# A depthwise convolution's taps multiplied into the ternary weights of the product ahead of it

## The chip, the cores and the metric

The kernel runs on one core of one Trainium2 chip. A core has TensorE (matrix products and transposes into PSUM banks), VectorE, ScalarE, GpSimd and SyncE (SP), each with its own instruction stream; semaphores order them. The metric is the device time of one execution in microseconds (us), the median of several runs.

## The reference, cut to what matters

Two layers of gated cross-attention and feed-forward over x (8 batches, 56 tokens, 128 channels) and a context (8 x 1500 x 128). The change touches the second layer's feed-forward, a quantised block with a convolution over tokens between its two products:

```python
def bit_linear(x, w):            # act_quant: rows to int8 steps; weight_quant: -1, 0, 1 times one scale
    xq = x + stop_gradient(act_quant(x) - x)
    wq = w + stop_gradient(weight_quant(w) - w)
    return einsum('bsd,hd->bsh', xq, wq)

h = bit_linear(x, w1)                                       # 128 -> 512
h = depthwise_conv1d(h.transpose(0, 2, 1), conv_w, conv_b)  # 3 taps, padding 1 at each batch's ends
h = silu(h.transpose(0, 2, 1))
return bit_linear(h, w2)                                    # 512 -> 128
...
x = x + tanh(g_xattn[1]) * _L1_xattn_ref(ctx_1024, ctx_1024, _layernorm(x), ...)
x = x + tanh(g_ffn[1]) * _L1_ffn_ref(_layernorm(x), ...)
```

## The kernel before, in words

Each engine has its own block of code, and the order of its work is written out by hand; there is no scheduler. The 448 tokens (8 batches x 56) are held as 4 tiles of 112. From 282 us on the kernel computes the second layer.

**Attention in pairs.** Batches go in four pairs p = 0 to 3. For each pair TensorE makes scores (pair_scores, L776), VectorE the row maximum (L1463), ScalarE the exponentials (L1069), TensorE transposes the probabilities in three blocks of four (L870), ScalarE copies them out (L1131), TensorE multiplies with the context (L878, 48 instructions), VectorE scales the result (pair_output, L1472), and TensorE and ScalarE transpose it (transpose_c, L794; evac_c, L1074). Banks of the small transposes are handed out in turn by the list TURNS. All four scores are made one pair ahead.

**Two halves.** Pairs 0 and 1 make the first half of the tokens (hf = 0), pairs 2 and 3 the second. Of each half: output_projection (L799), bias by half_y (L1080), half_to_tokens (L806), then VectorE adds it to x (L1408), normalises (L1165 to L1178, with a root on GpSimd, L1513 and L1515) and quantises (quantise_x, L1415 to L1425); xq_transposes (L812) and evac_xq (L1084) turn the quantised rows. In the old order the first half's projection sits in the middle of pair 2's values and its token transposes behind them; xq_transposes(0) comes after pair 3.

**The feed-forward of a half.** hidden_products (L819): four chunks c of 128 hidden channels, two of them to a bank; the left side is the ternary weights la("fw1") made by ternary (L1376 to L1378), the right side 224 columns of x_T. taps_and_silu on ScalarE copies each bank into hconv (L1095), rows with a margin of one token on either side, and scales the first tap with the convolution's bias (L1101); VectorE's convolution(hf) adds the second and third (L1434, L1435); ScalarE's silu follows chunk by chunk (L1090). hidden_to_tokens (L830) transposes, hidden_scales (L1442 to L1448) finds each token's scale, round_hidden (L1114) and clip_hidden (L1453) quantise, hq_transposes (L839) and evac_hq (L1121) turn back, output_products (L849) multiply and add_output (L1458) adds to x; SP stores the half (L359). keep_warm(n, bank) (L369) issues n products of ones whose result is not read: 30 before the first hidden_to_tokens, 24 before the second. Its instructions, and every fp32 product, show as two rows each.

## Time and profile before

| | us |
|---|---|
| median of 3 runs | 346.83 (346.38 to 347.06) |
| the profiled execution | 346.34 |
| its span, first to last instruction | 344.4 |
| TensorE busy | 317.4 (92%) |
| VectorE busy | 234.1 (68%) |
| ScalarE busy | 216.3 (63%) |
| GpSimd busy | 125.5 (36%) |
| mean granted TensorE clock | 0.997 of full |

Busy shares are averages over the whole span, and the change moves only its last 41 us. There a chain of waits tells more: it goes back from the last instruction, at each step to what released it. PE is TensorE, PEld its weight load, DVE VectorE, ACT ScalarE, POOL GpSimd, SPq SP's DMA issues; L12 is line 12 of the kernel. A row of the windows reads: stretch, its length, then busy us and instructions of PE, PEld, DVE, ACT and POOL, then TensorE's granted clock (1.00 is 2.4 GHz, 0.50 is 1.2 GHz), the DMA engines' busy share, and GB/s. The length of a merged row includes the tail of its last instruction, and PE's rows overlap by that tail. Tiles go by the tensor in which they lie: w_sb is also hconv and the rounded hidden rows, bank and banks are the high and low four PSUM banks, late the late weights.

### The profile page before, as it was taken

What the parts mean: (1) busy time and instruction counts of PE and PEld (TensorE: products, weight loads), DVE (VectorE), ACT (ScalarE), POOL (GpSimd) and SP (SyncE); (2) the same over time, 40 slices, a digit from 0 to 9 for tenths busy, and PEclk for the clock granted to TensorE, in tenths of its full rate; (3) what the DMA queues carried; (4) which work ended last, traced back from release to release, by engine and by line L of the source; (5) the groups of instructions that cost most, each with busy time, mean ns of one, the idle gap of its engine ahead of it and who ended that gap; (6) DMA issues with size and microseconds to landing.
All of it is one profiled execution on the core that took longest, in us unless ns stands there. A gap on an engine that the chain in (4) does not pass through costs nothing.

```text
span 344.4 us, 8347 instructions
## 1 busy us (share of the span) xinstructions
PE 317.4 (92%) x3366; PEld 254.9 (74%) x3366; DVE 234.1 (68%) x441; ACT 216.3 (63%) x339; POOL 125.5 (36%) x133
## 2 busy tenths in 40 slices
PE   7797999999999999999999988899988888998994
PEld 6466878878887887888877866878776755667883
DVE  6678667758857858677488282379999835434964
ACT  3544777577567676775665387778767655344564
POOL 6798647239355262262300073026453010001100
PEclk9999999999999999999999999999999999999998
DMA  7199926949739669389385492910000000000001
GB/s 233 46 224 240 255 77 159 252 90 226 210 111 221 142 160 235 80 191 229 99 202 128 155 282 80 253 34 2 1 0 0 2 0 2 0 3 3 0 2 27
DMA packets 15242, 40.10 MB, mean 116 GB/s; under 512 B 3978, under 2 KB 8202, under 8 KB 15204
## 3 DMA queue, kind: packets, MB, share of 16 engines
q1 hardware_dynamic: 13588, 35.16, 41.3%
q0 software_dynamic: 1328, 4.00, 4.8%
q8 instruction: 27, 0.44, 0.6%
q10 hardware_dynamic: 288, 0.41, 0.4%
q14 instruction: 11, 0.09, 0.1%
HBM read 18.13 MB, written 0.23 MB: 53 GB/s over the span
## 4 chain that ended last, share of the span: by engine, by line
PE 65%; DVE 21%; ACT 6%; issue 4%; POOL 2%; DVEq 0%; ACTq 0%; POOLq 0%
PE bank L428 11%; PE bank L505 10%; PE banks L481 9%; DVE rowmax L1246 8%; PE bank L415 5%; PE bank L404 5%; PE banks L776 2%; DVE h_lo L1331 2%; ACT probs L984 2%; PE bank L878 2%; PE bank L730 2%; PE bank L409 1%; PE bank L436 1%; PE banks L404 1%; PE bank L731 1%
## 5 line engine op out<-in xcount | busy, mean ns | idle before, releaser
L1246 DVE TENSOR_REDUCE rowmax<-bank 128x1 f32<-128x500 f32 x168 | 108.8, 676 | 26.0 <-PE bank L505 24.1
L984 ACT ACTIVATE probs<-banks 125x896 f32<-125x896 f32 x96 | 85.0, 917 | 34.6 <-PE bank L428 21.4
L505 PE MATMUL bank<-k_hi,qd_hi 128*128 128x500 f32 x168 | 69.6, 451 | 5.8 <-DVE rowmax L1246 2.5
L481 PE MATMUL banks<-q_st,k_st 97*125 97x224 f32 x384 | 59.3, 283 | 1.4 <-ACT probs L984 1.0
L481 PEld LDWEIGHTS banks<-q_st,k_st 97*125 97x125 f32 x384 | 52.5, 188 | 9.0 <-ACT probs L984 4.3
L505 PEld LDWEIGHTS bank<-k_hi,qd_hi 128*128 128x128 f32 x168 | 29.6, 189 | 19.0 <-DVE rowmax L1246 11.9
L428 PE MATMUL bank<-probs,v_aug 125*18 125x112 f32 x1536 | 41.5, 260 | 1.0 <-ACT probs L984 1.0
L428 PEld LDWEIGHTS bank<-probs,v_aug 125*18 125x18 f32 x1536 | 35.4, 98 | 8.7 <-ACT probs L984 5.8
L1562 POOL CAST k_hi<-k_f 128x500 fp32r<-128x500 f32 x21 | 12.6, 602 | 71.7 <-ACT k_f L916 66.7
L1625 POOL TENSOR_TENSOR w_lo<-w_sb,w_hi 128x512 fp32r<-128x512 f32 x16 | 22.6, 1427 | 28.9 <-DVE w_hi L1277 28.5
L1549 POOL TENSOR_TENSOR k_lo<-k_f,k_hi 128x500 fp32r<-128x500 f32 x24 | 30.0, 1254 | 4.2 <-ACT k_f L916 1.1
L1331 DVE TENSOR_TENSOR h_lo<-h_f,h_hi 128x448 fp32r<-128x448 f32 x32 | 27.6, 885 | 2.7 <-ACT h_f L1044 2.1
L415 PEld LDWEIGHTS bank<-early,ctx_T 128*125 128x125 f32 x168 | 21.1, 186 | 2.1 <-ACT v_aug L933 1.3
L1041 ACT ACTIVATE h_hi<-banks,late 128x448 fp32r<-128x448 f32 x24 | 15.3, 636 | 11.4 <-PE banks L710 10.8
L415 PE MATMUL bank<-early,ctx_T 128*125 128x128 f32 x168 | 22.1, 274 | 0.0
L1044 ACT ACTIVATE h_f<-banks,late 128x448 f32<-128x448 f32 x32 | 20.2, 630 | 0.3 <-PE banks L710 0.3
L933 ACT ACTIVATE v_aug<-bank 125x512 f32<-125x512 f32 x21 | 12.7, 603 | 9.5 <-PE bank L415 9.5
L404 PE MATMUL bank<-ctx_T,early 128*128 128x500 f32 x36 | 18.4, 593 | 0.0
L924 ACT ACTIVATE ctx_T<-bank 128x500 f32<-128x500 f32 x18 | 10.6, 591 | 11.4 <-PE bank L409 11.4
L1209 DVE COPY o_cur<-bank 128x224 f32<-128x224 f32 x8 | 3.1, 392 | 20.0 <-PE bank L428 20.0
L916 ACT ACTIVATE k_f<-bank,early 128x500 f32<-128x500 f32 x18 | 12.2, 678 | 6.7 <-PE bank L404 6.7
L730 PE MATMUL bank<-h_hi,w_hi 128*128 128x448 f32 x32 | 13.1, 410 | 2.2 <-DVE chosen_y L1351 2.2
(254 smaller groups left out, 550.1 us busy)
## 6 DMA issues: line engine op xcount, KB each, us to landing
k_st<-k_hi SPq DMA_DIRECT2D x64, 187.5 KB, 4.9
ctx_nat<-ctx_in SPq DMA_DIRECT2D x9, 672.0 KB
k_st<-k_lo SPq DMA_DIRECT2D x28, 187.5 KB, 5.8
ctx<-ctx_in SPq DMA_DIRECT2D x6, 672.0 KB
w_sb<-w_in POOLq DMA_DIRECT2D x4, 512.0 KB, 8.0
q_st<-qd_hi SPq DMA_DIRECT2D x64, 28.0 KB, 1.9
late<-late_in POOLq DMA_DIRECT2D x1, 861.5 KB, 8.6
q_st<-qd_lo SPq DMA_DIRECT2D x28, 28.0 KB, 2.1
```

Source lines behind the costliest of these rows:

```text
L404: mm(m[:, 0:CH], ea("wk"), ctx_T[:, n % 2, CH * j:CH * j + CH], start=True, stop=True).then_inc(sem("k_mm"), 1)
L415: last = mm(m[0:KT, D * i:D * i + D], ctx_T[:, n % 2, KT * t:KT * t + KT], ea("wv"), start=True, stop=True)
L428: last = mm(bank[OBANK][32 * j:32 * j + VW, at:at + VC], v_aug[0:KT, b % 2, t, g, :], probs[0:KT, (NT * b + t) % RING, VC * g:VC * g + VC] ...
L481: last = mm(bank[2 * (t % 2) + g // 2][0:KT, GC * (g % 2):GC * (g % 2) + GC], k_st[par][0:97, g, KT * t:KT * t + KT], q_st[0:97, par, GC * ...
L505: mm(bank[row_bank(b, u)][:, 0:CH], qd_hi[:, o, 128 * c:128 * c + 128], k_hi[:, o, CH * m:CH * m + CH], start=True, stop=True).then_inc(se ...
L730: mm(bk, hi, h_hi[:, n % (LAG + 1), :], start=(c == 0), stop=False)
L984: A(probs[0:KT, (NT * b + t) % RING, :].rearrange("p (a c) -> p a c", a=2), ps_all[0:KT, 2 * (t % 2):2 * (t % 2) + 2, 0:2 * GC], ACT.Exp). ...
L1044: A(h_f[:, n % 4, :], bank[n % 4][:, 0:NTOK], ACT.Gelu, bias=b1).then_inc(sem("gelu_done"), 1)
L1246: V.tensor_reduce(rowmax[:, NCH * c + m:NCH * c + m + 1], bank[row_bank(b, u)][:, 0:CH], AX.X, ALU.max)\
L1331: V.tensor_tensor(h_lo[:, n % (LAG + 1), :], h_f[:, n % 4, :], h_hi[:, n % (LAG + 1), :].bitcast(fp32), ALU.subtract)\
L1549: G.tensor_tensor(k_lo[:, n % 2, at], k_f[:, n % 2, at], k_hi[:, n % 2, at].bitcast(fp32), ALU.subtract)\
L1625: G.tensor_tensor(lo[:, e % 3, :], w, hi[:, e % 3, :].bitcast(fp32), ALU.subtract).then_inc(sem(name), 1)
```

## The change

The three taps are multiplied into the ternary weights: w1_taps[:, t, :] is la("fw1") times tap t of each hidden channel, three tensor products on GpSimd. For this the taps must lie along the row in every partition; SP spreads them with 12 small DMAs into one row, one to 16 partitions, and 7 to all. The quantised x goes into x_pad, rows of 58 with a zero at either end, and hidden_products now issues for every chunk three products on x_pad shifted by t, summed in the bank; each chunk has a bank of its own (HIDDEN_BANKS). The copies, the scaled first tap and convolution() are gone; ScalarE's silu reads the bank and takes the convolution's bias.

The order changes too. transpose_c and evac_c of pair 1 go to the start of pair 2, the first half's projection behind pair 2's first block of transposes and its token transposes ahead of pair 2's values. VectorE adds and normalises the first half before the output of pair 2. xq_transposes(0) goes into the middle of pair 3's values. Only the first chunk of hidden_products(0) stands before the second half's projection, the other three behind its token transposes. A silu of one column, whose result is not used, stands on ScalarE ahead of evac_c of pair 3. hq_transposes(0) goes ahead of hidden_to_tokens(1). keep_warm is 6, 6 and 12 in place of 30 and 24.

```diff
@@ -158,11 +158,14 @@
 
 
         y_T = q_f
-        hid = [hid0, o_all[:, :, :].rearrange("p b c -> p (b c)")]
+        hid1 = o_all[:, :, :].rearrange("p b c -> p (b c)")
         ctx_pair = [t[:, :, :] for t in (ctx_nat, ctx_1, ctx_2, ctx_3)]
         ctxT_3 = w1_sb[:, 0:2 * SK].rearrange("p (b k) -> p b k", b=2)
         ctxT_pair = [ctx_T[:, :, :], ctxT_1[:, :, :], ctxT_2[:, :, :], ctxT_3]
-        hconv = w1_sb[:, 0:FC * NB * SP1].rearrange("p (c b s) -> p c b s", c=FC, b=NB)
+        TAPS = 3
+        x_pad = hid0[:, 0:NB * SP1].rearrange("p (b s) -> p b s", b=NB)
+        w1_taps = at("w1_taps", KST0, [128, TAPS, F])
+        tap_rows = o_all[:, :, :].rearrange("p b c -> p (b c)")[:, 0:TAPS * F].rearrange("p (t f) -> p t f", t=TAPS)
 
         ps_high = ctx.enter_context(nc.psum_tensor("bank", [128, 4, 512], fp32))
         ps_all = ctx.enter_context(nc.psum_tensor("banks", [128, 4, 512], fp32))
@@ -170,7 +173,7 @@
         SBANK, OBANK, MBANK = 4, 6, 7
 
         hqT_view = ctx_T[:, 1, 0:FC * NTOK // 2].bitcast(bf16)
-        hq_f32 = w1_sb[0:TT, FC * NB * SP1:FC * NB * SP1 + NTT * F].rearrange("p (k f) -> p k f", k=NTT)
+        hq_f32 = w1_sb[0:TT, 0:NTT * F].rearrange("p (k f) -> p k f", k=NTT)
 
         x_v = x_d.rearrange("(k p) d -> p k d", p=TT)
         out_v = out_d.rearrange("(k p) d -> p k d", p=TT)
@@ -235,8 +238,12 @@
 
 
 
-        TURNS = [("P", p, j) if j < NCH else ("C", p - 1, 0) for p in range(NB // 2) for j in range(NCH + (p > 0))]
-        TURNS.append(("C", NB // 2 - 1, 0))
+
+
+        def rows_of(p):
+            return [("P", p, j) for j in range(NCH)]
+
+        TURNS = rows_of(0) + rows_of(1) + [("C", 0, 0), ("C", 1, 0)] + rows_of(2) + rows_of(3) + [("C", 2, 0), ("C", 3, 0)]
 
         def turn_bank(item):
             if item[0] == "P" and item[1] == 0:
@@ -249,13 +256,14 @@
 
         def out_bank(p):
 
-            return bank[2 if p == 0 else 5]
+            return bank[5 if p in (1, 2) else 2]
 
 
 
         HB, HT = NB // 2, NTT // 2
         HN = HT * TT
         HALF_BANKS = [(6, 7), (0, 1)]
+        HIDDEN_BANKS = [(6, 7, 5, 4), (0, 1, 2, 3)]
 
         def q_count(b):
 
@@ -353,6 +361,18 @@
             sp.wait_ge(sem("pv_done"), NT * NB)
             load_pair(2)
             load_pair(3)
+            sp.wait_ge(sem("att0_mm"), 2)
+            taps = la("convw").rearrange("p (c t) -> p c t", c=FC)
+            for t in range(TAPS):
+                for c in range(FC):
+                    sp.dma_start(tap_rows[0:1, t, 128 * c:128 * c + 128], taps[:, c, t]).then_inc(sem("taps_row"), 16)
+            sp.wait_ge(sem("taps_row"), 16 * TAPS * FC)
+            sp.dma_start(tap_rows[1:16, :, :].rearrange("p t f -> p (t f)"),
+                         tap_rows[0:1, :, :].rearrange("p t f -> p (t f)").unsqueeze(1).to_broadcast([1, 15, TAPS * F]))\
+                .then_inc(sem("taps_sixteen"), 16)
+            sp.wait_ge(sem("taps_sixteen"), 16)
+            for i in range(1, 8):
+                sp.dma_start(tap_rows[16 * i:16 * i + 16, :, :], tap_rows[0:16, :, :]).then_inc(sem("taps_spread"), 16)
             for hf in range(2):
                 half = slice(HT * hf, HT * hf + HT)
                 sp.wait_ge(sem("x4_done"), HT * (hf + 1))
@@ -812,23 +832,24 @@
                     last = tp(bank[HALF_BANKS[hf][0]][:, TT * i:TT * i + TT], xn[:, HT * hf + i, :], ident[0:TT, 0:TT])
                 last.then_inc(sem("xq_tp"), 1)
 
-            def hidden_products(hf):
+            def hidden_products(hf, cs):
+
                 pe.wait_ge(sem("xq_T"), hf + 1)
-                pe.wait_ge(sem("fw1_q"), 1)
-                for c in range(FC):
-                    last = mm(bank[HALF_BANKS[hf][c // 2]][:, HN * (c % 2):HN * (c % 2) + HN], la("fw1")[:, 128 * c:128 * c + 128],
-                              x_T[:, HN * hf:HN * hf + HN], start=True, stop=True)
-                    if c % 2:
-                        last.then_inc(sem("h1_mm"), 1)
+                pe.wait_ge(sem("x_edges"), 1)
+                pe.wait_ge(sem("w1_taps"), TAPS)
+                for c in cs:
+                    for t in range(TAPS):
+                        last = mm(bank[HIDDEN_BANKS[hf][c]][:, 0:HN], w1_taps[:, t, 128 * c:128 * c + 128],
+                                  x_pad[:, HB * hf:HB * hf + HB, t:t + SQ], start=(t == 0), stop=(t == TAPS - 1))
+                    last.then_inc(sem("h1_mm"), 1)
 
             def hidden_to_tokens(hf):
                 pe.wait_ge(sem("silu_done"), FC * (hf + 1))
-                pe.wait_ge(sem("h1_read"), FC // 2 * (hf + 1))
                 for i in range(HT):
                     k = HT * hf + i
                     for c in range(FC):
                         last = tp(bank[HALF_BANKS[hf][i]][0:TT, 128 * c:128 * c + 128],
-                                  hid[1][:, NTOK * c + TT * k:NTOK * c + TT * k + TT], ident)
+                                  hid1[:, NTOK * c + TT * k:NTOK * c + TT * k + TT], ident)
                     last.then_inc(sem("h_tok"), 1)
 
             def hq_transposes(hf):
@@ -863,38 +884,46 @@
                 if 1 < p + 1 < NB // 2:
                     pair_scores(p + 1)
                 pe.wait_ge(sem("exp1_done"), p + 1)
+                if p == 2:
+                    transpose_c(1)
                 for j in range(NCH):
                     m = turn(("P", p, j))
                     for i in range(TPC):
                         t = TPC * j + i
                         last = tp(m[0:KT, 128 * i:128 * i + 128], p_row[p % 2][:, KT * t:KT * t + KT], ident)
                     last.then_inc(sem("pt_done"), 1)
+                    if (p, j) == (2, 0):
+                        output_projection(0)
+                if p == 1:
+                    transpose_c(0)
+                if p == 2:
+                    half_to_tokens(0)
                 if p >= 1:
-                    transpose_c(p - 1)
+                    pe.wait_ge(sem("c_nat"), p)
                 for t in range(NT):
                     if t % TPC == 0:
                         pe.wait_ge(sem("p_T"), NCH * p + t // TPC + 1)
                     for bb in range(2):
                         last = mm(out_bank(p)[64 * bb:64 * bb + 64, 0:D], p_T[0:KT, 128 * t + 64 * bb:128 * t + 64 * bb + 64],
                                   ctx_pair[p][0:KT, bb, D * t:D * t + D], start=(t == 0), stop=(t == NT - 1))
-                    if (p, t) == (2, 5):
-                        output_projection(0)
+                    if (p, t) == (3, 5):
+                        xq_transposes(0)
+                        transpose_c(2)
                 last.then_inc(sem("pv1_done"), 1)
-                if p == 2:
-                    half_to_tokens(0)
-            xq_transposes(0)
+            hidden_products(0, range(1))
             transpose_c(NB // 2 - 1)
             output_projection(1)
-            hidden_products(0)
             half_to_tokens(1)
-            keep_warm(30, bank[2])
+            hidden_products(0, range(1, FC))
+            keep_warm(6, bank[2])
             hidden_to_tokens(0)
+            keep_warm(6, bank[2])
             xq_transposes(1)
-            hidden_products(1)
-            keep_warm(24, bank[2])
+            hidden_products(1, range(FC))
+            hq_transposes(0)
             hidden_to_tokens(1)
-            hq_transposes(0)
             output_products(0)
+            keep_warm(12, bank[2])
             hq_transposes(1)
             output_products(1)
 
@@ -1081,29 +1110,16 @@
 
             def evac_xq(hf):
                 act.wait_ge(sem("xq_tp"), hf + 1)
-                A(x_T[:, HN * hf:HN * hf + HN], bank[HALF_BANKS[hf][0]][:, 0:HN], ACT.Copy).then_inc(sem("xq_T"), 1)
-
-            def taps_and_silu(hf):
-                def silu(c):
-                    act.wait_ge(sem("conv_done"), FC * hf + c + 1)
+                act.wait_ge(sem("x_edges"), 1)
+                A(x_pad[:, HB * hf:HB * hf + HB, 1:1 + SQ], bank[HALF_BANKS[hf][0]][:, 0:HN].rearrange("p (b s) -> p b s", b=HB), ACT.Copy)\
+                    .then_inc(sem("xq_T"), 1)
+
+            def silus(hf):
+                for c in range(FC):
+                    act.wait_ge(sem("h1_mm"), FC * hf + c + 1)
                     at = NTOK * c + HN * hf
-                    A(hid[1][:, at:at + HN], hid[0][:, at:at + HN], ACT.Silu).then_inc(sem("silu_done"), 1)
-
-                act.wait_ge(sem("conv_edges"), 1)
-                for i in range(FC // 2):
-                    act.wait_ge(sem("h1_mm"), FC // 2 * hf + i + 1)
-                    A(hconv[:, 2 * i:2 * i + 2, HB * hf:HB * hf + HB, 1:1 + SQ],
-                      bank[HALF_BANKS[hf][i]][:, 0:2 * HN].rearrange("p (c b s) -> p c b s", c=2, b=HB), ACT.Copy)\
-                        .then_inc(sem("h1_read"), 1)
-                for c in range(FC):
-
-                    act.wait_ge(sem("h1_read"), FC // 2 * hf + c // 2 + 1)
-                    A(hid[0][:, NTOK * c + HN * hf:NTOK * c + HN * hf + HN].rearrange("p (b s) -> p b s", b=HB),
-                      hconv[:, c, HB * hf:HB * hf + HB, 0:SQ], ACT.Identity,
-                      scale=la("convw")[:, 3 * c:3 * c + 1], bias=la("convb")[:, c:c + 1]).then_inc(sem("tap0"), 1)
-                    if c >= 1:
-                        silu(c - 1)
-                silu(FC - 1)
+                    A(hid1[:, at:at + HN], bank[HIDDEN_BANKS[hf][c]][:, 0:HN], ACT.Silu, bias=la("convb")[:, c:c + 1])\
+                        .then_inc(sem("silu_done"), 1)
 
             def round_hidden(hf):
 
@@ -1123,6 +1139,8 @@
 
             pair_exp(0)
             for p in range(NB // 2):
+                if p == 2:
+                    evac_c(1)
                 for j in range(NCH):
                     n = NCH * p + j
                     act.wait_ge(sem("pt_done"), n + 1)
@@ -1131,19 +1149,21 @@
                     A(p_T[0:KT, 512 * j:512 * j + 512], bank[turn_bank(("P", p, j))][0:KT, :], ACT.Copy).then_inc(sem("p_T"), 1)
                     if (p, j) == (0, 1):
                         pair_exp(1)
-                if p >= 1:
-                    evac_c(p - 1)
+                    if (p, j) == (2, 0):
+                        half_y(0)
+                if p == 1:
+                    evac_c(0)
                 if 1 < p + 1 < NB // 2:
                     pair_exp(p + 1)
-                if p == 2:
-                    half_y(0)
             evac_xq(0)
+            evac_c(2)
+            A(tgate[:, 0:1], ea("bq"), ACT.Silu)
             evac_c(NB // 2 - 1)
             half_y(1)
-            taps_and_silu(0)
+            silus(0)
             evac_xq(1)
             round_hidden(0)
-            taps_and_silu(1)
+            silus(1)
             evac_hq(0)
             round_hidden(1)
             evac_hq(1)
@@ -1425,16 +1445,6 @@
                     last = V.tensor_scalar(xn[:, k, :], xn[:, k, :], MAGIC, small[:, 7, k:k + 1], ALU.subtract, ALU.mult)
                 last.then_inc(sem("xq_done"), 1)
 
-            def convolution(hf):
-                batches = slice(HB * hf, HB * hf + HB)
-                cw = la("convw")
-                for c in range(FC):
-                    y = hid[0][:, NTOK * c + HN * hf:NTOK * c + HN * hf + HN].rearrange("p (b s) -> p b s", b=HB)
-                    dve.wait_ge(sem("tap0"), FC * hf + c + 1)
-                    link(V.scalar_tensor_tensor(y, hconv[:, c, batches, 1:1 + SQ], cw[:, 3 * c + 1:3 * c + 2], y, ALU.mult, ALU.add))
-                    V.scalar_tensor_tensor(y, hconv[:, c, batches, 2:2 + SQ], cw[:, 3 * c + 2:3 * c + 3], y, ALU.mult, ALU.add)\
-                        .then_inc(sem("conv_done"), 1)
-
             def hidden_scales(hf):
 
                 for i, k in enumerate(tiles(hf)):
@@ -1481,22 +1491,20 @@
                     ternary(0, "fw1", la("fw1"))
                 if p == 1:
                     ternary(1, "fw2", fw2_q)
+                if p == 2:
+                    add_attention(0)
+                    layernorm("ln3", tiles(0), 1)
                 pair_output(p)
-            add_attention(0)
-            layernorm("ln3", tiles(0), 1)
             quantise_x(0)
             pair_output(NB // 2 - 1)
             add_attention(1)
-            variances("ln3", tiles(1))
-            convolution(0)
-            normalise_rows("ln3", tiles(1), 2)
+            layernorm("ln3", tiles(1), 2)
             quantise_x(1)
             hidden_scales(0)
-            convolution(1)
             clip_hidden(0)
             hidden_scales(1)
+            add_output(0)
             clip_hidden(1)
-            add_output(0)
             add_output(1)
 
 
@@ -1646,9 +1654,12 @@
             pool.wait_ge(sem("moe_y"), 1)
             G.memset(qt_pad, 0.0).then_inc(sem("qt_zero"), 1)
             rsqrt("ln2")
-            pool.wait_ge(sem("s1_mm"), NB // 2)
-            G.memset(hconv[:, :, :, 0], 0.0)
-            G.memset(hconv[:, :, :, SP1 - 1], 0.0).then_inc(sem("conv_edges"), 1)
+            G.memset(x_pad[:, :, 0], 0.0)
+            G.memset(x_pad[:, :, SP1 - 1], 0.0).then_inc(sem("x_edges"), 1)
+            pool.wait_ge(sem("fw1_q"), 1)
+            pool.wait_ge(sem("taps_spread"), 16 * 7)
+            for t in range(TAPS):
+                G.tensor_tensor(w1_taps[:, t, :], la("fw1"), tap_rows[:, t, :], ALU.mult).then_inc(sem("w1_taps"), 1)
             for hf in range(2):
                 rsqrt("ln3", range(HT * hf, HT * hf + HT), hf + 1)
```

## Rows read from the trace of the kernel before

**Rows 1.** Windows by stage, TensorE's stretches; columns are explained above.
```profile
313.00:317.00 4.00, 2.74 (x28) 2.12 (x25) 2.05 (x10) 0.91 (x3) 0.00 (x0) 1.00 0.01 2
...
318.20:325.00 6.80, 6.80 (x63) 6.80 (x62) 5.89 (x19) 5.13 (x10) 1.23 (x2) 1.00 0.00 0
...
334.50:341.40 6.90, 4.72 (x40) 3.59 (x40) 4.47 (x15) 4.12 (x7) 0.00 (x0) 1.00 0.06 14
341.40:344.40 3.00, 0.00 (x0) 0.00 (x0) 0.33 (x1) 0.00 (x0) 0.00 (x0) 0.63 0.18 44
```

**Rows 2.** Chain of waits, last 41 us: start, length (us), engine, tile, line.
```profile
309.45 0.55 DVE x_tok L1408 x2
...
314.49 0.29 DVE xn L1425
...
315.71 0.27 ACT c_T L1074
...
316.67 1.53 PE bank L819 x8
...
319.71 1.28 ACT L1090
...
334.62 0.40 ACT o_all L1090
...
335.06 1.09 PE banks L830 x8
...
338.98 0.62 PE banks L839 x4
```

**Rows 3.** Groups by form, 304 to 345 us: busy us, mean ns; idle before.
```profile
L369 PE MATMUL banks<-ones 128*128 128x128 f32 x108 | 12.4, 275 | 0.0
...
L1101 ACT ACTIVATE hid<-w_sb,late 128x224 f32<-128x224 f32 x8 | 4.3, 566 | 0.0
L1435 DVE SCALAR_TENSOR_TENSOR hid<-w_sb,late,hid 128x224 f32<-128x224 f32 x8 | 3.6, 452 | 0.3
...
L1090 ACT ACTIVATE o_all<-hid 128x224 f32<-128x224 f32 x8 | 3.1, 388 | 2.0 <-DVE hid L1435 2.0
...
L1095 ACT ACTIVATE w_sb<-bank 128x448 f32<-128x448 f32 x2 | 1.1, 547 | 0.5 <-PE bank L819 0.4
...
L1080 ACT ACTIVATE q_f<-bank,c 128x224 f32<-128x224 f32 x1 | 0.4, 448 | 0.0
```

**Rows 4.** TensorE's timeline: start, length, line, tiles, shapes, count.
```profile
195.18 2.43 PE L451 MATMUL bank<-o_all,woslot 128*128 128x336 f32 x8
...
305.20 0.28 PE L794 MATMUL banks<-early,c_nat 128*128 128x128 f32 x1
...
306.87 0.65 PE L799 MATMUL bank<-c_T,wvo 128*128 128x224 f32 x2
...
308.91 0.43 PE L806 MATMUL bank<-early,q_f 128*112 128x128 f32 x2
...
311.21 2.84 PE L878 MATMUL bank<-ctx,p_T 125*64 125x128 f32 x48
...
318.24 6.86 PE L369 MATMUL banks<-ones 128*128 128x128 f32 x60
```

**Rows 5.** VectorE's timeline: the ternary weights' last step and the last scale.
```profile
290.03 0.43 DVE L1378 TENSOR_SCALAR late<-late 128x512 f32<-128x512 f32 x1
...
337.27 0.17 DVE L1446 RECIPROCAL small<-small 112x2 f32<-112x2 f32 x1
```

**Rows 6.** SP's timeline and two lines' own rows: ns min/median/max, first and last start.
```profile
193.54 22.71 SPq L296 DMA_DIRECT2D ctx<-ctx_in  x12
...
L312 SPq DMA_DIRECT2D k_st<-k_hi x56: 512/822/1933, 30.7 to 181.1; - x56
...
DMA to landing us min/median/max: 2.7/5.1/7.9
...
L1625 POOL TENSOR_TENSOR w_lo<-w_sb,w_hi x16: 1278/1362/1699, 198.7 to 260.3; 128x512 fp32r<-128x512 f32 x16
```

## The prediction

> **What bounds the kernel now.** I read the views in this order: the windows by stage (is TensorE's clock full, and who is busy), the chain of waits over the last 41 us, the groups of instructions by form in that stretch, TensorE's timeline, and last the DMA rows. The change touches nothing that computes before the last layer's attention, so only the stretch from about 303 us to 344.4 us can move. In the windows TensorE looks like the bound of that stretch (6.80 of 6.80 us busy from 318.20 to 325.00) [rows 1]. It is not: 60 of the instructions there are warming products whose result nobody reads, 6.86 us of them from 318.24 on, and L369 holds 12.4 us in all, 108 instructions [rows 3, 4]. The chain says what does bound: after the first-layer products (L819) it runs through ScalarE and VectorE, with a table load of 1.28 us at 319.71 in it [rows 2]. Their work is the convolution: per half, two copies from the bank (L1095, 547 ns), four scaled first taps (L1101, 566 ns), four pairs of multiply-adds on VectorE (L1434 and L1435; the second 452 ns, and I take the first the same), four silus (L1090, 388 ns) [rows 3]. The second half's convolution ends at 335.02, when the last silu (334.62, 0.40 us) lets its transposes start at 335.06 [rows 2].
>
> **What is removed.** Both copies, all taps and all multiply-adds: 4 x 0.547 + 8 x 0.566 = 6.7 us of ScalarE and 16 x 0.452 = 7.2 us of VectorE [rows 3]. All of it was between a hidden product and its silu, most of it on the chain. The silu's table load (1.28 us, on the chain [rows 2]) is moved by the dummy silu to the place between the evacuation of C(2) and that of C(3). There ScalarE is free from about 313.4 (below) until C(3) is transposed at about 315.5, so 1.3 us plus the dummy is covered, with some 0.5 us to spare; without that cover the late part would show on C(3) and all behind it.
>
> **What is added on TensorE.** 24 products of 128x224 in place of 8. One product is two instructions, and eight instructions take 1.53 us [rows 2], so a product costs 0.38 us: a half takes 12 x 0.38 = 4.6 us against 1.5. The shifted right side is four runs of 56 with a gap. The trace has such a view: the output slots (L451) read six runs of 56 out of rows of 224, and eight instructions of 336 columns take 2.43 us, of which about 0.16 is the last one's tail: 0.283 us each, 0.84 ns a column [rows 4]. L819 without a gap gives 1.53 / (8 x 224) = 0.85 ns. So the gap costs nothing in the nearest row. A shift by one 4-byte element is not in the trace; its bounds are 0 (it can't be quicker than the same columns without a gap) and, above, the longest 224-column instruction (L799: two instructions in 0.65 us, 0.33 each, tail included, against 0.19) [rows 4]: +0.14 an instruction. I take nothing, by L451, and keep the other end as a rival. The Trainium skill, SBUF — State Buffer, Door 1, states that each access that crosses to a new 16-byte line of SBUF pays a penalty; a shifted run crosses one line more than an aligned one. By that rule the products would be dearer by an amount the page doesn't give; the row of L451, whose runs start on aligned columns, can't speak for the shift.
>
> **What is added elsewhere.** SP issues 12 + 1 + 7 DMAs that spread the taps over partitions, behind its loads, which are issued by 193.54 + 22.71 = 216.25, and after that it waits only for the output [rows 6]. The nearest DMA rows are the stackings of L312: up to 1.93 us to issue and 7.9 us to landing [rows 6]. At those worst values: 12 x 1.93 + 7.9, then 1.93 + 7.9, then 7 x 1.93 + 7.9, together 62 us, so by 278; at the medians about 216 + 14.9 + 5.9 + 10.8 = 248. GpSimd then makes three products 128x512 after the ternary weights are there (290.03 + 0.43 = 290.46 [rows 5]); its subtraction of that shape took up to 1.70 us [rows 6], so 295.6 at the latest. They are wanted at 314. The cost is nothing, and no one is queued behind: GpSimd's next work is a root of about 308. ScalarE's x evacuation now writes a row with a margin; priced as before.
>
> **The walk.** I put the new program on the old times.
> (1) Pair 2. From the end of the fourth scores to the end of pair 2's values TensorE runs the same list in another order: the c transposition first, then the output projection behind the first block of transposes. These are the 0.65 us of L799 and 0.28 of L794 that before stood later [rows 4]. ScalarE's copy of c (0.27 [rows 2]) falls under the first block. Tokens of the first half move from behind 24 value steps and the second half of the projection's stretch to ahead of them: ready at about 306.2 (309.34, which is 308.91 + 0.43 [rows 4], less the 2.84 of a pair's values and 0.3 for what closes up).
> (2) So VectorE's chain of that half starts at 306.2. Before, it ran from 309.45 to 314.49 + 0.29 = 314.78, 5.33 us [rows 2]; the output of pair 2 now stands within it, +0.55. Quantised rows at 312.1. TensorE asks for them in the middle of pair 3's values: 311.21 less 0.28 for the c transposition that moved behind, less about 0.1 for a wait that the new order fills, plus half of 2.84 [rows 4], at 312.2. A margin of 0.1: at worst a few tenths of stall here. Pair 3 ends at 314.05 before (311.21 + 2.84 [rows 4]); I take 314.1.
> (3) Three products (1.14), c(3) transposed and copied, second projection, its bias (0.45 [rows 3]), tokens: 315.25, 315.9, 316.5, 317.0, 317.4. Now the tokens go ahead of nine products.
> (4) Nine products, 317.3 to 320.7; last silu at 321.3, under the first six warming products. One of these is two instructions of 6.86 / 60 = 0.114 us, 0.23 us [rows 4]: to 322.1. Eight transposes (at most 1.09 [rows 2]) to 323.0, six more warming products to 324.4. The second half's rows are quantised at 317.4 + 5.3 = 322.8 and so wait for TensorE. It has become the bound from 317.3 on, by its own list.
> (5) x transposes 0.43 (as L806 [rows 4]), copy at most 0.45 (as L1080 [rows 3]): products from 325.3, 24 instructions, to 329.8. The last silu ends at 330.5, covered by the first half's eight hidden transposes (0.8 us), so the second half's go at 330.6. Before: 335.06 [rows 2]. That is 4.4 us.
> (6) From there to the scale (337.27 + 0.17 = 337.44 [rows 5]) it was 2.38 us: 333.0. Rounding and clipping took until 338.98, 1.5 us more [rows 2]: 334.5 for the first tile. But TensorE runs eight transposes and the output products to 332.4 (both together 1.8 us; 1.09 each is the bound by L830 [rows 2]) and then twelve warming products, 2.75 us: 335.1. This stands in the way: hidden transposes of the second half start at 335.1 where they started at 338.98 [rows 2], 3.9 us sooner; without the twelve it would be 4.5. The end behind them is unchanged.
>
> **Sum.** 3.9 us, less 0.1 for step 2: 3.8. The profiled execution took 346.34 us (344.4 of span and 1.94 around it), so 342.5; the median of the runs shown is 0.49 us higher, so the forecast is 343.0.
>
> **Rivals.**
> A. *VectorE is late in step 2, and the tails of steps 3 and 5 are longer than the rows.* For: the 0.1 us of margin, and four handovers in a row with nothing between them. Each late by 0.3 to 0.5: 344.5. Against: each of them has its row.
> B. *The first silus and the last transposes need no warmth and data is sooner than I think:* TensorE's list can't shrink, so at best step 2 has no stall and the output store, which no longer overlaps the first half's, is a few tenths quicker: 342.2.
> C. *Slower: the shifted reads.* 18 + 24 = 42 instructions lie on the path. At +0.14 us: +5.9, 348.9. It decides from 3.8 / 42 = 0.09 us an instruction, 0.28 where 0.19 was. Against: L451. The page on SBUF named above speaks for it.
> D. *Slower too: the clock.* There are 30 warming products fewer (54 to 24). If the clock fell to 1.2 GHz from the sparse stretch around 316 on, the 4.6 and 3.4 us of products and 1.8 of transposes double: +9.8, the warming products not counted: some 353. In the trace TensorE was busy for 2.74 of 4.00 us from 313.00 and for 4.72 of 6.90 from 334.50, at a granted clock of 1.00 (2.4 GHz) both times; it fell (0.63 mean) only after its last product [rows 1]. The new list is nowhere sparser: in 315.2 to 317.4 it idles about 0.9 us. The Trainium skill, TensorE: Matmul & The Clock Gate, Part 4, says that transposes don't count as activity the way products do; by that rule the clock would be lost where the new list has sixteen transposes in a row (329.8 to 331.5). The stretch from 334.50, mostly transposes, speaks against it.
> E. *It doesn't do what it says:* the taps' weights are late. They would need to be some 20 us later than the worst rows give: 1 in 100, left out of the range.
>
> **How the numbers follow.** Forecast 0.68, A 0.12, B 0.07; something small and unseen that eats all but 0.7 us 0.05; C 0.04, D 0.03, E 0.01. The predicted time is the forecast's, 343.0. The range 341.9 to 344.8 holds the forecast, B and A: 0.87, less what their own spread leaves out. Within 0.2% (0.7 us, about what a measurement of this kernel can tell from no change) is 0.05, slower 0.08, faster 0.87.
>
> **What would show it.** Each step has its mark after: (1) the first half's token transposes before pair 2's values; (2) the x transposes within pair 3 and their wait; the table load before the copy of C(3); (4) no idle between products, warming products and transposes up to 324; (5) 24 instructions in 4.6 us; (6) the last hidden transposes right behind the warming products, with ScalarE and VectorE idle ahead of them; the clock at 1.00 up to the end. The prediction is wrong if a product takes over 0.28 us an instruction, if the granted clock drops before 338, or if the x rows of either half come after TensorE asks.

## The result, and the profile after

The median went from 346.94 to 341.37 us (4 runs each): ratio 0.9836, 95% interval 0.9807 to 0.9865. The two profiled executions took 346.34 and 341.22 us, 5.1 us apart, where the prediction's sum says 3.8. The forecast was 343.0, and the measured time lies below its range (341.9 to 344.8): the direction and the bound (TensorE's own list) held, the size did not.

The executions profiled here differ by up to 2.35 us before the stretch that the change moves: the fourth scores start between 300.65 and 303.00, and where they start at 302.49 or later the mean granted clock of the first 40 us is 0.96 instead of 1.00. So the profiled executions are compared from the start of the fourth scores (L776 before, L796 after) to the start of the last add (L1458, L1468), and from there to the end of the span. Before that is 40.73 and 3.02 us, after 35.94 and 2.72: 4.79 and 0.30 us.

The windows of the kernel after, columns as in [rows 1]:

```profile
320.00:325.00 5.00, 4.55 (x40) 4.34 (x38) 4.48 (x17) 1.02 (x4) 0.00 (x0) 1.00 0.00 0
325.00:330.00 5.00, 5.00 (x29) 4.95 (x30) 0.85 (x2) 2.78 (x6) 0.00 (x0) 1.00 0.00 0
330.00:334.00 4.00, 4.00 (x43) 4.00 (x42) 2.86 (x9) 2.61 (x5) 0.00 (x0) 1.00 0.00 0
334.00:337.00 3.00, 2.18 (x22) 1.72 (x20) 1.15 (x4) 1.33 (x3) 0.00 (x0) 1.00 0.15 38
```

TensorE is full from 325 to 334 at a clock of 1.00, up to 331.7 with work that is read and then with twelve warming products. VectorE waits for it and not the other way round: VectorE, 5.89 of 6.80 us busy from 318.20 on before [rows 1], has 0.85 of five from 325 on. TensorE's timeline has this row for the first half's x transposes:

```profile
311.95 0.41 PE L832 MATMUL bank<-early,xn 112*128 112x112 f32 x2
```

No wait stands behind it: its rows were ready (VectorE's last step began at 311.17 and took 0.48). The chain of waits after, to be held against [rows 2]:

```profile
313.94 1.33 PE bank L842 x6
...
315.74 0.66 PE banks L819 x2
...
316.92 0.43 PE banks L826 x2
317.35 3.41 PE bank L842 x18
320.76 1.34 PE banks L389 x12
322.10 0.87 PE bank L851 x8
322.97 1.34 PE banks L389 x12
...
324.95 4.81 PE banks L842 x24
329.76 0.77 PE bank L860 x8
330.53 0.88 PE banks L851 x8
331.40 0.45 PE bank L870 x8
331.85 2.73 PE banks L389 x24
334.58 0.40 PE banks L860 x4
```

Before, this stretch alternated between ScalarE and VectorE; up to 334.98 it is one list of TensorE, broken only by the copies and biases near 315.5, 316.5 and 324.5. L389 are the warming products: 5.41 us of the list. By the timeline the second half's hidden transposes (L851) start at 330.36, before at 335.06 [rows 2]; the last ones (L860) at 334.42, before at 338.98.

The taps were no cost. SP's timeline has the first copies, in a stretch in which no transfer is awaited:

```profile
216.65 9.02 SPq L368 DMA_DIRECT2D o_all<-late  x12
233.44 0.95 SPq L370 DMA_DIRECT2D o_all<-o_all  x1
```

GpSimd's timeline has the products of the taps:

```profile
290.62 3.18 POOL L1662 TENSOR_TENSOR w_taps<-late,o_all 128x512 f32<-128x512 f32 x3 [13.29 <-DVE late L1398]
```

Three in 3.18 us, ready at 293.8, 20 us before TensorE wants them.

### The profile page after: what moved, and what is told of

Same layout as the page of the kernel before. It is cut to its first block, busy times and chain, and to the rows that moved or that the text cites. A ratio compares the mean times of both kernels' runs of the same rounds, so it can differ in the third digit from the quotient of the medians.

```text
span 339.4 us, 8290 instructions
## 1 busy us (share of the span) xinstructions
PE 315.7 (93%) x3338; PEld 254.3 (75%) x3338; DVE 227.5 (67%) x425; ACT 211.2 (62%) x328; POOL 128.1 (38%) x136
## 3 DMA queue, kind: packets, MB, share of 16 engines
q1 hardware_dynamic: 15570, 35.95, 45.5%
## 4 chain that ended last, share of the span: by engine, by line
PE 71%; DVE 17%; issue 4%; ACT 4%; POOL 2%; DMA 1%; DVEq 0%; ACTq 0%; POOLq 0%
PE bank L448 11%; PE bank L525 10%; PE banks L501 9%; DVE rowmax L1266 8%; PE bank L435 5%; PE bank L424 5%; PE banks L796 2%; DVE h_lo L1351 2%; ACT probs L1013 2%; PE banks L907 2%; PE bank L907 2%; PE bank L750 2%; PE banks L389 2%; PE bank L429 2%; PE banks L842 1%
## 5 line engine op out<-in xcount | busy, mean ns | idle before, releaser
L1521 POOL TENSOR_SCALAR rstd<-meanvar 112x1 f32<-112x1 f32 (+3 forms) x7 | 1.6, 229 | 37.1 <-DVE meanvar L1192 37.1
```

## The experiments

Each stretch in this table is from one profiled execution: from the fourth scores to the last add, and from there to the end. Ratios are to runs of the kernel before that were timed beside each group of experiments.

| run | what | stretch | end | median (runs) | ratio to before, interval |
|---|---|---|---|---|---|
| before | | 40.73 | 3.02 | | |
| after | | 35.94 | 2.72 | 341.37 (4) | 0.9836 (0.9807-0.9865) |
| e1 | after once more | 35.95 | 2.77 | 342.34 (6) | 0.9856 (0.9815-0.9898) |
| e2 | no warming | 34.48 | 2.72 | 341.52 (6) | 0.982 (0.9776-0.9865) |
| e3 | none in the middle | 34.69 | 2.71 | 340.17 (6) | 0.9805 (0.9765-0.9844) |
| e4 | none at the end | 36.00 | 2.78 | 341.95 (6) | 0.9851 (0.981-0.9892) |
| e5 | old entry of half 0 | 37.84 | 2.72 | 343.53 (4) | 0.9893 (0.9858-0.9927) |
| e6 | no dummy silu | 35.95 | 2.73 | 341.46 (4) | 0.9835 (0.9808-0.9862) |
| e7 | before, dummy silu | 40.44 | 3.07 | 346.46 (10) | 0.999 (0.9971-1.001) |
| e8 | tokens late | 38.84 | 2.77 | 344.52 (10) | 0.9922 (0.9892-0.9951) |
| e9 | stores together | 35.95 | 3.49 | 342.47 (2) | 0.9859 (0.983-0.9887) |
| e10 | one tap's product | 32.37 | 2.79 | 337.99 (4) | 0.9738 (0.9712-0.9764) |
| e11 | fold alone | 45.26 | 2.75 | 351.4 (4) | 1.0123 (1.0099-1.0146) |
| e12 | single taps in the waits | 34.19 | 2.72 | 340.02 (5) | 0.9788 (0.977-0.9806) |
| e13 | before, 12 and 12 warm | 42.08 | 3.12 | 348.78 (10) | 1.0035 (1.0-1.007) |

**e1, the changed kernel again.**

> The changed kernel once more, to fix the size of its gain on one chip with the runs beside it. The walk of the prediction gives a gain of 3.8 us, the first timing gave 5.6 by the medians and 5.1 by the two profiled executions. If the profiled pair is right: ratio 0.985 (341.7 us). If the prediction was right and the chip was off: 0.989.

The stretch repeats within 0.01 us, so the changed kernel's side of the profiled pair is right (the kernel before was profiled once). The median is 1 us higher: three of the six runs lie at 343.0 to 343.5 with a mean clock of 0.994 or 0.995, the profiled one with its late opening among them, and three at 341.2 to 341.7 with 0.998 or more.

**e2, no warming products.**

```diff
-            keep_warm(6, bank[2])      # both groups
-            keep_warm(12, bank[2])
```

> The changed kernel without its 24 warming products (6, 6 and 12). Theory of TensorE's list (it is the bound from 317 us on): hidden transposes of the first half wait for the silus alone (0.65 us sooner), the x transposes of the second half for VectorE alone (at 322.8 where it was 324.15), the last hidden transposes for the clip: 1.4 us sooner at the products, 1.6 us sooner at the end, so about 339.7. Rival, the clock: TensorE then idles 2.4 us ahead of the last transposes and four times about half a microsecond before; if the granted clock falls to 0.50, the 4.8 us of products or the last 0.9 + 0.9 us of transposes and products double, and the kernel is 1 to 5 us slower than the changed one.

1.46 us sooner in the stretch against 1.6 expected. The six runs lie between 339.52 and 342.31, so the medians don't tell it from the changed kernel. TensorE idles 2.27 us ahead of the last transposes (335.11), and the clock still reads 1.00 up to 337 and 0.82 over the next half microsecond, in which the last products end.

**e3, none in the middle.**

```diff
-            keep_warm(6, bank[2])      # both groups; the 12 at the end stay
```

> The changed kernel without the two groups of 6 warming products, the 12 ahead of the last transposes stay. TensorE's list as the bound: 1.35 us sooner at the second half's products, and all of it to the end, since the 12 close the gap as before: about 340.0. Rival, data as the bound (VectorE's chain of the second half): 0 to 0.3 us. Rival, the clock: granted clock below 1.00 somewhere between 321 and 330, slower.

1.25 us sooner for 2.67 us of warming products taken out: the list is the bound, with little room behind it. TensorE now waits 0.54 us for the silus and 0.45 us for VectorE's x rows. The granted clock stayed at 1.00 up to the last add; TensorE idled several times, 0.54 us at most.

**e4, none at the end.**

```diff
-            keep_warm(12, bank[2])
```

> The changed kernel without the 12 warming products alone. The prediction said that they stand in the way of 0.6 us. By the trace after, the first tile's clip ends at 334.15 and the transposes start at 334.42, and the second clip ends at 334.63: 0.1 to 0.3 us sooner. Rival, the clock: TensorE idles 2.4 us there; if the granted clock falls, the last transposes and products (1.8 us) double and the kernel is 0.5 to 1.8 us slower.

No gain: 36.00 against 35.94, though the last transposes start 0.29 us sooner after the fourth scores. The windows say where the 0.29 us went:

```profile
333.80:335.00 1.20, 0.24 (x5) 0.09 (x2) 1.13 (x5) 0.08 (x1) 0.00 (x0) 1.00 0.00 0
335.00:336.00 1.00, 0.00 (x0) 0.00 (x0) 0.93 (x5) 1.00 (x2) 0.00 (x0) 1.00 0.00 0
...
338.00:339.00 1.00, 0.80 (x7) 0.47 (x4) 0.44 (x2) 0.15 (x1) 0.00 (x0) 0.53 0.00 0
```

The row of the last output products:

```profile
337.73 1.15 PE L870 MATMUL banks<-fw_q,ctx_T 128*112 128x128 bf16 x8 [0.25 <-ACT ctx_T L1136]
```

TensorE idles 2.27 us, and from 338 on its clock is near the lower level: the last output products take 1.15 us in place of 0.86. The prediction's reading that these twelve stand in the way is right in kind (the first tile was clipped before they ended) and twice too large, 0.29 us and not 0.6. In this execution the clock took it back. In e2, with the same idle time of 2.27 us, the fall came too late to cost that: from the last transposes to the last add it is 2.37 us there and 2.61 here, and e2's stretch is 0.21 us shorter than that of e3, which keeps the twelve. So what they are worth is not settled by one execution of each.

**e5, the old entry of the first half.**

```diff
-                if p == 2:
-                    transpose_c(1)
...
-                    if (p, t) == (3, 5):
-                        xq_transposes(0)
-                        transpose_c(2)
+                    if (p, t) == (2, 5):
+                        output_projection(0)
...
+            xq_transposes(0)
```

(ScalarE's, VectorE's and the banks' order go with it.)

> The changed kernel with the old order of the first half: pair 1's c transposition and the first projection within and behind pair 2's values, x transposes of the first half behind pair 3, VectorE's adding and normalising behind the output of pair 2. If the early entry carries a good part: the first chunk's products wait for the x rows until about 315.7 and push c(3), the second projection and the second half's tokens from 316.9 to about 318.6, so 1.6 us slower than the changed kernel (about 343.0 where that has 341.3). Rival: the early entry is hidden anyway, since TensorE's list is as long in either order: 0 to 0.3 us slower.

1.90 us slower. The x transposes stand at 315.21 again, behind VectorE, and the second half's tokens at 319.12, after 316.92 (its fourth scores start 0.30 us later):

```profile
315.21 0.41 PE L832 MATMUL bank<-early,xn 112*128 112x112 f32 x2 [0.77 <-DVE xn L1436]
```

Within the changed kernel the early entry is 1.9 of the 4.8 us. The other 2.9 belong to the fold, the tokens' new place and the fewer warming products together. No run puts the new order into the kernel before without the fold, so what it would gain there stays open.

**e6 and e7, the table load.**

```diff
-            A(tgate[:, 0:1], ea("bq"), ACT.Silu)      # e6, from the changed kernel
```
```diff
+            A(tgate[:, 0:1], ea("bq"), ACT.Silu)      # e7, to the kernel before
             evac_xq(0)
```

> The changed kernel without the dummy silu, so that the table load comes at the first silu. The prediction counted the load's 1.28 us among what leaves the chain. If TensorE's list is the bound from 317 us on: the load runs from 316.9 to 318.2, the third and fourth silu wait for their products as before: 0. Rival: the load is on the path again, 1.3 us slower.

> The kernel before with the dummy silu alone, ahead of the x copy of the first half, where ScalarE idles 3.3 us. By the chain of the kernel before the load lies on the path: 1.2 us faster (about 345.2). Rival: the first half's silus are awaited by warming products (30 of them end at 324.9) and VectorE's x rows, so the gain ends there: 0 to 0.3 us.

e6: nothing, 35.95. ScalarE's timeline shows the load in a gap that it had anyway, with the later silus waiting for their products:

```profile
317.07 1.28 ACT L1121 ACT_TABLE_LOAD   x1
318.37 0.79 ACT L1121 ACTIVATE o_all<-bank,late 128x224 f32<-128x224 f32 x2
319.85 0.45 ACT L1121 ACTIVATE o_all<-bank,late 128x224 f32<-128x224 f32 x1 [0.69 <-PE bank L842]
```

e7: 0.29 us of the 1.28. In the kernel before the load stood in the chain [rows 2], but VectorE worked under it; with the load gone ScalarE's first silu waits for VectorE instead:

```profile
321.15 0.39 ACT L1090 ACTIVATE o_all<-hid 128x224 f32<-128x224 f32 x1 [1.02 <-DVE hid L1436]
```

**e8, the second half's tokens late.**

```diff
-            half_to_tokens(1)
             hidden_products(0, range(1, FC))
+            half_to_tokens(1)
```

> The changed kernel with the second half's token transposes behind all of the first half's products, as they stood before. VectorE's chain of the second half starts 3.3 us later, at 320.6, its rows are ready at 326.0 where TensorE asks at 324.2: 1.7 us slower than the changed kernel. If TensorE's list alone were the bound, with slack on VectorE's side above 3 us: 0.

2.90 us slower. The x transposes wait 1.93 us for VectorE and start at 325.54, 1.4 us later than in the changed kernel. The windows show the other 1.5 us:

```profile
323.00:325.50 2.50, 0.61 (x6) 0.42 (x4) 2.33 (x11) 0.00 (x0) 0.00 (x0) 1.00 0.00 0
325.50:326.40 0.90, 0.41 (x3) 0.21 (x3) 0.90 (x2) 0.36 (x1) 0.00 (x0) 0.81 0.00 0
326.40:328.00 1.60, 1.60 (x4) 1.49 (x5) 0.97 (x6) 0.89 (x2) 0.00 (x0) 0.50 0.00 0
328.00:330.00 2.00, 2.00 (x8) 1.85 (x8) 0.85 (x2) 1.01 (x2) 0.00 (x0) 0.63 0.00 0
```

and so does TensorE's timeline:

```profile
326.40 6.30 PE L842 MATMUL banks<-hid,w_taps 128*128 128x224 f32 x24 [0.45 <-ACT hid L1114]
```

The second half's products take 6.30 us where the changed kernel's take 4.81: the clock is at 1.2 GHz (0.50) when they begin. That is rival D, in a kernel one line away. Its ten runs fall into three from 342.4 to 342.8, with a mean clock of 1.00 over the run, and seven from 344.4 to 346.4 with 0.990 to 0.995. That fits a clock that is lost in some executions and kept in others, but a late opening lowers the mean too, and only one of the ten was profiled.

**e9, both stores at the end.**

```diff
-                sp.wait_ge(sem("x4_done"), HT * (hf + 1))
+                sp.wait_ge(sem("x4_done"), HT * 2)
```

> The changed kernel, but the first half's store is issued only when the second half is done, so that both stores follow each other as at the end of the kernel before. From the start of the last add to the end of the span it was 3.02 us before and is 2.72 us after. If the first store in front of the second costs the difference: 3.0 to 3.4 us. Rival, the difference is of another kind (a tail that the program's length sets): 2.7 us.

The stretch is unchanged and the end 3.49 us: a first store directly ahead of the second costs 0.77 us. Before, the first store was issued at 340.07 and the second at 341.76, each about 2.0 us to landing, so they overlapped by 0.3 us. After, VectorE adds the first half's output ahead of the second half's clipping, and the first store goes at 333.75. So stores that overlap do lengthen the end; that the 0.3 us of overlap is worth just the 0.30 us is inferred from this.

**e10, one tap's product.** The outer taps are left out of the sum.

```diff
-                    for t in range(TAPS):
+                    for t in (1,):
...      (start and stop of the product are both True)
```

> The changed kernel with the middle tap's product alone (the two outer taps are left out of the sum): 16 of 24 products less, 6.1 us of TensorE, 5.3 of it on the path of its list. If the list were the bound all the way, 5.3 us faster than the changed kernel. By the walk VectorE's rows (322.1), the scale and the rounding of the first half take over: 3.6 us faster, about 337.7. Rival: TensorE then idles for up to 2 us in places and loses its clock, under 3 us faster.

3.57 us faster, as expected from the walk. So of the 6.1 us of added products 3.6 show in the time. Behind the rest stand other engines: TensorE now waits 0.79 us for VectorE's x rows, 0.31 us for its clipping and 0.28 us for the last silu. The first of these waits:

```profile
322.91 0.41 PE L832 MATMUL banks<-early,xn 112*128 112x112 f32 x2 [0.79 <-DVE xn L1445]
```

**e11, the fold alone.** The edit is against the changed kernel; the old entry of e5 goes with it, and the dummy silu is left out.

```diff
-            hidden_products(0, range(1))
             transpose_c(NB // 2 - 1)
             output_projection(1)
+            hidden_products(0, range(FC))
             half_to_tokens(1)
-            hidden_products(0, range(1, FC))
-            keep_warm(6, bank[2])
+            keep_warm(30, bank[2])
             hidden_to_tokens(0)
-            keep_warm(6, bank[2])
             xq_transposes(1)
             hidden_products(1, range(FC))
+            keep_warm(24, bank[5])
+            hidden_to_tokens(1)
             hq_transposes(0)
-            hidden_to_tokens(1)
             output_products(0)
-            keep_warm(12, bank[2])
```

> The folded taps alone: old order of the first half, old order of the tail, all products of the first half behind the second projection, 30 and 24 warming products as before, no dummy silu. TensorE's list as the bound: products of the first half end at 321.1 where they ended at 318.2, the second half's tokens 3 us later, 30 warming products behind them to 328.2, second half's products 329.9 to 334.5, 24 more to 340.0: 4.8 us slower than the kernel before, about 351. Rival: what leaves ScalarE and VectorE (14 us of work) is worth more than the list's growth, 2 to 4 us faster than before.

4.53 us slower than before, 1.2% clear of noise. The removal of 14 us of ScalarE's and VectorE's work gains nothing by itself, because 4.6 us of products then stand in front of 6.86 us of warming products that nothing hides any more:

```profile
323.39 6.86 PE L389 MATMUL banks<-ones 128*128 128x128 f32 x60
330.09 1.04 PE L851 MATMUL bank<-early,o_all 128*112 128x128 f32 x8
```

Both halves' hidden products are 6.1 us longer than before (32 instructions more, 0.19 us each), and 4.5 of that show.

**e12, single taps in the waits.** hidden_products takes the taps as a second list here, and the middle warming products are left out as in e3.

```diff
-            hidden_products(0, range(1))
+            hidden_products(0, (0,), (0,))        # chunk 0, tap 0
             transpose_c(NB // 2 - 1)
+            hidden_products(0, (0,), (1, 2))
             output_projection(1)
+            hidden_products(0, (1,), (0,))
             half_to_tokens(1)
-            hidden_products(0, range(1, FC))
-            keep_warm(6, bank[2])                 # both groups
+            hidden_products(0, (1,), (1, 2))
+            hidden_products(0, range(2, FC))
-            keep_warm(12, bank[2])
+            keep_warm(10, bank[2])
```

> An attempt at a better version: no warming products in the middle, 10 in place of 12 at the end, and the first half's products cut at single taps, so that the transposition of c(3) goes behind the first product, two products fill the wait for its copy and one the wait for the second projection's bias. TensorE idles nowhere more than 0.5 us ahead of the last transposes. 1.3 us from the middle (as measured without those groups), 0.4 to 0.5 from the tokens and 0.2 from the end: 1.9 us faster than the changed kernel, 339.4. Rival: VectorE's chain of the second half is not released sooner or the clock falls: 340.0 or more.

1.75 us sooner in the stretch, 340.02 us, the lowest median of all the kernels here that compute the whole block. It is 0.5 us better than e3 in the profile, and the medians (340.02 and 340.17, ratios 0.9788 and 0.9805) don't tell the two apart.

**e13, the kernel before with fewer warming products.**

```diff
-            keep_warm(30, bank[2])
+            keep_warm(12, bank[2])
...
-            keep_warm(24, bank[2])
+            keep_warm(12, bank[2])
```

> The kernel before with 12 and 12 warming products in place of 30 and 24. If the gain of the change came from the shorter list of warming products: 2 to 4 us faster than before. By the chain of the kernel before nothing waits for them for long (the first group ends 0.8 us behind the last silu, but VectorE is busy with x rows until 326.4; the second ends before the last silu): 0 by the data. The clock is the rival: TensorE would idle about 4 us before the first hidden transposes' successors and 2.7 us before the second half's, and as in the run with late tokens the second half's products and the transposes then take up to twice as long: 0 to 1.5 us slower.

1.35 us slower in the stretch; the medians' interval (1.0 to 1.007) reaches down to no difference, and it rules out the 2 to 4 us that fewer warming products alone would have had to bring. TensorE idles 3.07 us ahead of the first hidden transposes and its clock falls, in the windows and in TensorE's timeline:

```profile
322.00:324.00 2.00, 0.22 (x2) 0.03 (x1) 1.57 (x5) 1.73 (x5) 0.39 (x1) 1.00 0.00 0
324.00:326.00 2.00, 0.70 (x4) 0.71 (x5) 1.89 (x6) 0.78 (x2) 0.00 (x0) 0.83 0.00 0
326.00:328.00 2.00, 1.64 (x8) 1.13 (x6) 1.91 (x8) 0.00 (x0) 0.00 (x0) 0.50 0.00 0
```

The rows of TensorE:

```profile
325.30 1.96 PE L830 MATMUL bank<-early,o_all 128*112 128x128 f32 x8 [3.07 <-ACT o_all L1090]
...
328.69 3.35 PE L819 MATMUL banks<-x_T,late 128*128 128x224 f32 x8 [0.45 <-ACT x_T L1084]
```

Transposes of 1.04 us take 1.96, products of 1.78 take 3.35. The idle time alone doesn't decide it: in this same execution TensorE idles 2.49 us more ahead of the second half's hidden transposes, and its clock stays at 1.00 behind them:

```profile
337.32 1.08 PE L830 MATMUL banks<-early,o_all 128*112 128x128 f32 x8 [2.49 <-ACT o_all L1090]
```

So the kernel before could not spare 30 of its 54 warming products in this execution. The changed kernel, with 16 real products more, runs at 1.00 with 24 of them, and with 12 (e3).

## Why the prediction was right and wrong, by its steps

*What bounds the kernel* held: the warming products were no bound before. But the shares within it were read too literally. The load's 1.28 us "on the chain" was worth 0.29 before (e7) and nothing after (e6). An entry in the chain is worth what is late behind it, and here VectorE was.

*Added products*: 24 instructions take 4.65 us up to the start of the next (4.81 with the last one's tail) against 4.6, with a median of 352 ns each as L819 had. The shift by one element costs nothing that shows, and rival C falls. The Trainium skill (SBUF — State Buffer, Door 1) states a penalty for each access that crosses to a new 16-byte line; these 352 ns show none for the shift.

*Steps 1 and 2* held in order, with a little to spare: VectorE starts on the tokens at 305.8 where 306.2 was expected, and its x rows are ready 0.3 us ahead of TensorE's asking, so there is no stall. The 0.1 us set aside for it was not needed. e5 puts the early entry at 1.9 us.

*Step 4*, that TensorE's own list becomes the bound from 317 on, is what e3, e6 and e10 show: 1.25 us for 2.7 us of warming products taken out (the rest was cover for the silus and VectorE), nothing for the table load, 3.57 for 16 products.

*Step 6 failed in its size.* This is the step that the miss comes from first. The transposes and output products that I took at 1.8 us took 1.33 (0.88 and 0.45): I bounded the eight bf16 products by L830's fp32 transposes. L849's own last four take 0.45 us in the chain before, of which 0.22 is one instruction's length, so an estimate for eight in a row is 0.5 to 0.6 us without the last one's tail, not 0.9. With 0.3 us from copies and tails taken too long in steps 4 and 5, the last transposes started at 334.42, which is 334.33 on the old times, instead of 335.1. The sentence that without the twelve it would be 4.5 us, 0.6 more, was twice too large in the data (0.29) and gained nothing in e4.

*The end "is unchanged"* was wrong, a term put at nothing. From the last add to the end of the span it is 0.30 us shorter, and e9 shows that overlapping stores lengthen it. From the start of the last transposes to the last add it is 2.26 us in place of 2.40, since both tiles are clipped by about the time the transposes start and TensorE no longer waits for the second. I had the store in rival B and gave it 0.07; that rival's 342.2 was no lower bound, because "TensorE's list can't shrink" took my terms for the list's own length.

*The sum*, term by term: 3.8 predicted, 0.1 for the stall that wasn't, 0.7 to 0.8 in steps 4 to 6, 0.14 and 0.30 at the end: 5.1, the profiled pair's difference. The medians differ by 5.6; the other half microsecond is less than the 1.8 us over which the four runs before spread, and no cause is shown for it.

*Rival D*, the clock, did not come true for this kernel, yet it is real: e8, e4 and e13 pay it. By the Trainium skill (TensorE: Matmul & The Clock Gate, Part 4) transposes don't count as products do. This trace doesn't bear out the loss that the prediction drew from it: the changed kernel has sixteen in a row from 329.60 to 331.24 at a granted clock of 1.00; no run here has a stretch of transposes alone long enough to show more.

## What to carry to other kernels

Folding a cheap elementwise stage into a matrix product pays only if the products find room in TensorE's list: the same fold cost 4.5 us with the old padding and order (e11) and came with a gain of 5.1 where the padding was cut and the order changed. Price such a change by walking the new instruction order of the engine that receives the work, with its own rows for each kind of instruction, and not by what disappears from the chain. Warming products are a price against the clock, and whether some can go is read from the granted clock of a run without them: twelve in the middle of the changed kernel could (e3, 1.25 us), thirty of the kernel before could not (e13).

## What the runs showed of the hardware

The granted clock fell to 1.2 GHz after TensorE had idled 1.93 us (e8) and 3.07 us (e13), with sparse work around; gaps of half a microsecond (e3) did not do it. The fall shows after TensorE has started again, and not always at the same distance: with the first instructions behind the 3.07 us (0.51 from 325.30), behind the 1.93 us within 0.9 us (0.81), behind 2.27 us only 1.7 us later in e4 (0.66 from 338.00) and 1.9 us or more in e2. Behind 2.49 us in e13 the clock read 1.00 for another 4.7 us, up to 342. So what an idle time costs depends on what still has to run by then. What it costs is plain in rows of equal instructions: eight of 224 columns 1.78 and 3.35 us, eight transposes 1.04 and 1.96 us. A 112 KB store issued directly behind another one of its size lengthened the end by 0.77 us. A table load of 1.28 us on ScalarE is free where ScalarE has to wait anyway (e6), and moving it away brings only what is not late behind it (e7, 0.29). The first 40 us, which no experiment touches, ran at a mean clock of 0.96 or 1.00 from one execution to the next, and the changed kernel's two profiled executions differ there by 1.9 us; why was not tried.
